# Batch 0 of a cross-attention: low parts on VectorE, score evictions on ScalarE, late rows normalised in two groups

## What was changed

In batch 0 GpSimd no longer subtracts low parts; VectorE does all eight, and asks for each three chunks ahead of the scores instead of one. ScalarE evicts and scales the scores of the first seven chunks, and VectorE then takes both tiles' maxima in one reduction from SBUF; the last chunk stays as it was. The reciprocal root of batch 1's rows moves from ScalarE and VectorE to GpSimd, and ScalarE loads its Exp table right after its first square root. In the weighing of batches 0 and 1 the two late row tiles are normalised at groups 9 and 11 instead of both at 9.

```diff
-LATE_STATS, LATE_ROOT, LATE_NORM, LATE_TURN, LATE_COPY = 4, 10, 9, 12, 14
+LATE_STATS, LATE_ROOT, LATE_NORM, LATE_TURN, LATE_COPY = 4, 10, [9, 11], 12, 14
-ROOT_FIRST, ROOT_SECOND = [0, 0, 1, 3], [2, 4, 5, 6]
+ROOT_FIRST, ROOT_SECOND = [0, 1, 2, 4], [3, 5, 6, 7]
+ACT_EVICTS = CHUNKS - 1
-ON_POOL = [[1, 3, 5], [2, 4, 6], [2, 4, 6], [2, 4, 6]]
+ON_POOL = [[], [2, 4, 6], [2, 4, 6], [2, 4, 6]]
@@ GpSimd
+                if b == 0:
+                    root(1, FIRST_AT[1], ROOT_FIRST[1])
                 for ch in ON_POOL[b]:
@@ ScalarE
             deviation(0)
+            nc.scalar.activation(act_pause[:, 1:2], zeros[:, 0:1], ACT.Exp)
             setup_copy(0)
...
+                    def scores_evicted(ch):
+                        for t in range(TPB):
+                            act.wait_ge(scores_done, ch * TPB + t + 1 + FIRST)
+                            nc.scalar.activation(scores[t][:, ch * BANK:(ch + 1) * BANK], score_bank(ch, t), ACT.Copy,
+                                                 scale=float(D) ** -0.5).then_inc(scores_out, 1)
...
                         ctx_out(ch)
-                        if b == 0 and ch == SPLIT:
-                            deviation(1)
-                            act.wait_ge(consts, N_CONST)
-                            nc.scalar.activation(act_pause[:, 1:2], zeros[:, 0:1], ACT.Exp)
+                        if b == 0 and ch >= SPLIT:
+                            scores_evicted(ch - SPLIT)
...
                     if b == 0:
+                        for ch in range(CHUNKS - SPLIT, ACT_EVICTS):
+                            scores_evicted(ch)
+                        act.wait_ge(consts, N_CONST)
                         setup_copy(1)
@@ VectorE
-            def normalise(s):
+            def normalise(s, rows=None):
                 two = slice(2 * s, 2 * s + 2)
-                if s < 2:
+                if s == 0:
                     dve.wait_ge(sd_ready, FIRST_AT[s])
                     then(nc.vector.reciprocal(rstd[:, two], sd[:, two]))
                 else:
                     dve.wait_ge(rstd_ready, ROOT_FIRST[s])
-                for t in range(2 * s, 2 * s + 2):
+                for t in rows or range(2 * s, 2 * s + 2):
...
                     if b == 0:
                         ctx_low(b, 0)
                         queries_low(0)
+                        for ch in range(1, SPLIT):
+                            ctx_low(b, ch)
                     for ch in range(CHUNKS):
-                        if ch + 1 < CHUNKS and ch + 1 not in ON_POOL[b]:
-                            ctx_low(b, ch + 1)
-                        for t in range(TPB):
+                        ahead = ch + (SPLIT if b == 0 else 1)
+                        if ahead < CHUNKS and ahead not in ON_POOL[b]:
+                            ctx_low(b, ahead)
+                        if b == 0 and ch < ACT_EVICTS:
+                            dve.wait_ge(scores_out, (ch + 1) * TPB + FIRST)
+                            both = region_s[:, :].rearrange("p (t k) -> p t k", t=TPB)[:, :, ch * BANK:(ch + 1) * BANK]
+                            then(nc.vector.tensor_reduce(cmax[:, :, ch], both, axis=X_AXIS, op=ALU.max))
+                        for t in range(TPB if b > 0 or ch >= ACT_EVICTS else 0):
...
-                        if b < 2 and g == LATE_NORM:
-                            normalise(b + 2)
+                        if b < 2 and g in LATE_NORM:
+                            at = (b + 2) * TPB + LATE_NORM.index(g)
+                            normalise(b + 2, range(at, at + 1))
```

## What the kernel has to compute

```python
x = x + xattn(layernorm(x), ctx)      # below
x = x + local_attn(layernorm(x))      # 16 heads, windows of 64
x = x + moe(layernorm(x))             # 8 experts, top 2

def xattn(h, ctx):
    bf = h @ w1.T + b1
    attn = softmax(bf @ ctx.T / sqrt(256))           # 256 x 4096 per batch
    return concat([h, attn @ ctx]) @ w2.T + b2
```

## Where the time went without the edit

| what | value |
| --- | --- |
| median of 3 runs | 601.02 us (598.97 to 601.5) |
| the profiled execution's own time | 599.96 us |
| its span | 598.2 us |
| PE busy | 571.6 us (96%) |
| DVE busy | 414.6 us (69%) |
| ACT busy | 332.5 us (56%) |
| POOL busy | 254.5 us (43%) |

### Profiler output for the unedited kernel

How to read it: one execution, slowest core, us unless ns; L and a number is a source line. 1 busy time by engine, 2 the same in 40 slices (tenths; PEclk the granted TensorE clock), 3 DMA queues, 4 the chain that set the end, 5 groups by cost and what they waited for, 6 DMA issues and landing times.

```text
span 598.2 us, 9977 instructions
## 1 busy us (share of the span) xinstructions
PE 571.6 (96%) x3765; PEld 487.6 (82%) x3765; DVE 414.6 (69%) x701; ACT 332.5 (56%) x564; POOL 254.5 (43%) x259
## 2 busy tenths in 40 slices
PE   7799999999999999989999989999999999999995
PEld 5589988998799889967676867888888888888884
DVE  3866686668656865579888688676767676777761
ACT  4337535753476455628766827565647474747450
POOL 6366347534742484334544620333333333333212
PEclk9999999999999999999999989999999999999998
DMA  8993086008600200000002966999999999999642
GB/s 291 424 413 157 1 329 233 1 2 324 239 1 2 71 1 2 1 1 1 2 2 75 397 260 240 339 323 342 332 345 329 339 333 354 337 343 323 226 154 88
DMA packets 25166, 119.27 MB, mean 199 GB/s; under 512 B 2640, under 2 KB 8912, under 8 KB 14096
## 3 DMA queue, kind: packets, MB, share of 16 engines
q1 hardware_dynamic: 20752, 112.48, 49.9%
q0 software_dynamic: 4368, 6.16, 5.3%
HBM read 113.52 MB, written 6.42 MB: 200 GB/s over the span
## 4 chain that ended last, share of the span: by engine, by line
PE 80%; DVE 11%; ACT 2%; issue 2%; POOL 2%; DMA 2%; POOLq 0%; SPq 0%; DVEq 0%; ACTq 0%
PE psum L1653 20%; PE psum L1430 14%; PE psum L1670 13%; PE psum L1384 12%; PE psum L1290 11%; PE psum L1346 2%; DVE head_max L963 2%; DVE region_a L968 1%; DMA region_w<-ctx_cols_dram 1%; PE psum L1528 1%; POOL wide_low L562 1%; DVE wide_low L985 1%; PE psum L1312 1%; PE psum L1392 1%; PE psum L1502 1%
## 5 line engine op out<-in xcount | busy, mean ns | idle before, releaser
L677 ACT ACTIVATE wide_high<-region_a 128x1024 fp32r<-128x1024 f32 (+1 forms) x104 | 105.2, 1011 | 97.7 <-PE psum L1653 90.2
L1120 DVE TENSOR_TENSOR wide_low<-region_a,wide_high 128x1024 fp32r<-128x1024 f32 x92 | 112.4, 1224 | 58.2 <-ACT wide_high L677 58.2
L1670 PE MATMUL psum<-region_a,region_w 128*128 128x256 f32 x368 | 83.3, 379 | 0.0
L1430 PE MATMUL psum<-turned_high,wide_low 128*128 128x256 f32 x256 | 78.6, 307 | 2.9 <-DVE turned_low L1046 2.4
L1046 DVE TENSOR_TENSOR turned_low<-psum,turned_high 128x512 fp32r<-128x512 f32 x64 | 43.7, 690 | 54.2 <-ACT turned_high L677 54.1
L1653 PE MATMUL psum<-wide_low,turned_high 128*128 128x512 f32 x184 | 78.2, 425 | 0.2 <-DVE turned_high L1222 0.2
L1670 PEld LDWEIGHTS psum<-region_a,region_w 128*128 128x128 f32 x368 | 69.7, 190 | 10.0
L1653 PE MATMUL psum<-wide_high,turned_low 128*128 128x512 f32 x184 | 72.5, 394 | 0.0
L1430 PE MATMUL psum<-turned_high,wide_high 128*128 128x256 f32 x256 | 72.2, 282 | 0.0
L1430 PE MATMUL psum<-turned_low,wide_high 128*128 128x256 f32 x256 | 72.1, 282 | 0.0
L1653 PE MATMUL psum<-wide_high,turned_high 128*128 128x512 f32 x184 | 72.1, 392 | 0.0
(11 more groups left out here) (223 smaller groups left out, 1196.3 us busy)
## 6 DMA issues: line engine op xcount, KB each, us to landing
region_a<-up_weights_dram SPq DMA_DIRECT2D x23, 2048.0 KB, 9.1
region_a<-down_weights_dram SPq DMA_DIRECT2D x23, 1024.0 KB, 7.3
region_w<-ctx_cols_dram SPq DMA_DIRECT2D x32, 512.0 KB, 9.3
region_a<-ctx_dram SPq DMA_DIRECT2D x16, 1024.0 KB, 12.2
third_weights<-third_weights_dram SPq DMA_DIRECT2D x1, 1035.0 KB, 26.0
residual<-x_dram SPq DMA_DIRECT2D x4, 256.0 KB, 7.8
sums_by_token<-residual SPq DMA_DIRECT2D x2, 512.0 KB, 9.5
normed_rows<-region_s SPq DMA_DIRECT2D x4, 256.0 KB, 6.6
```

The lines of the kernel that those rows point to most:

```text
L677: return nc.scalar.activation(dst, src, ACT.Copy)
L1120: nc.vector.tensor_tensor(w_lo[:, k % RING], group_of(k), w_hi[:, k % RING].bitcast(F32), ALU.subtract).then_inc(low_ready, 1)
L1430: last = nc.tensor.matmul(bank[6 + c][:, 0:NTOK], v[:, value_slot(b, g), k, c * P:(c + 1) * P], p[:, g % 2, k, :], start=g == 0 and k == 0 ...
L1670: last = nc.tensor.matmul(to[:, 0:D], hidT[n][:, ic * P:(ic + 1) * P], rows, start=ic == 0, stop=ic == IC - 1)
```

## Forecast, written ahead of the run

The prediction took TensorE to set the end of batch 0's score phase, at 2.7 us per undisturbed chunk. Gains of 5.7 us there and 1.8 us in the weighing, 7.5 us off 601.0, gave 593.5 us, range 591.0 to 597.5.

## On the chip

Run time went down by 1.5%.

| | before | after |
| --- | --- | --- |
| median (range) | 600.85 us (598.97 to 601.5, 4 runs) | 590.79 us (590.48 to 591.01, 4 runs) |
| the profiled execution's own time | 599.96 us | 590.69 us |
| first to last score matmul of batch 0, by their starts | 28.62 us | 22.13 us |

The ratio is 0.9849, with a 95% interval of 0.9825 to 0.9872. The change takes 1.5% off.

What follows compares the result with a forecast made beforehand.

Steps and rivals of the forecast that it cites:

- the waits and the slow chunk: Batch 0 scores: TensorE's two waits for VectorE low parts, 4.3 us, plus a chunk at clock 0.64, 2.0 us; together 6.3 us.
- the look-ahead and GpSimd's absence together: Batch 0 scores: after the change VectorE is three chunks ahead and GpSimd no longer works beside it; no separate sizes.
- The score phase: Batch 0, first to last score matmul: 6.3 us of waits and slow chunk, less 0.6 us, net gain 5.7 us.
- its last maxima: End of batch 0's scores: statistics and normalising leave VectorE late, so 0.6 us is taken off the gain.
- The late rows: Weighing of batches 0 and 1: normalising one late row at a time saves 0.9 us per batch, 1.8 us in all.
- 0.2 us of wait per batch: Weighing of batches 0 and 1: TensorE's wait left after splitting the late rows, down from 1.1 us per batch.
- The load: Batch 0 scores, per chunk: ScalarE 2.26 us, VectorE 2.6 us, both under TensorE's 2.7 us, VectorE only just.
- The slower case: Batch 0 scores: VectorE's chain over 3.6 us a chunk loses 8 us; about 601 or 602 us; no own chance given.

## Afterwards

### Why the prediction was right, and where its sizes were off

**The main cause.** Before the change, two operations of VectorE, a chunk's low part and the normalising of batch 1's rows, stood for 4.0 us in all while GpSimd subtracted low parts. VectorE worked only one chunk ahead, so TensorE waited 4.3 us behind them, and the chunk after the second wait ran at a granted clock of 0.64 and took 4.7 instead of 2.7 us. With only GpSimd's low parts of batch 0 given to VectorE, the kernel before took 593.7 us beside 599.0, and the score phase went from 28.62 to 22.93 us. One of two cures brings most of it, and both are not needed: with GpSimd at work as before, but VectorE three chunks ahead (and the smaller moves of the root and the table load), the phase took 23.69 us. The whole change gives 22.13 us. The forecast had the waits and the slow chunk, but not why VectorE was late: it named the look-ahead and GpSimd's absence together, without saying which takes the waits away, and nothing in it speaks of operations that stand.

**The score phase: predicted 5.7 us, measured 6.5.** The forecast added the waits and the slow chunk, 6.3 us, and that was near. It then took off 0.6 us because VectorE would be late with its last maxima. This step failed. ScalarE's first two exponentials, one of each row tile, before, then after:

```profile
40.44 0.72 ACT L722 ACTIVATE region_s<-region_s,neg_max 128x512 f32<-128x512 f32 x1 [4.43 <-DVE neg_max L1034]
...
41.81 0.72 ACT L722 ACTIVATE region_s<-region_s,neg_max 128x512 f32<-128x512 f32 x1 [0.55 <-DVE neg_max L1034]
```

```profile
34.52 0.72 ACT L732 ACTIVATE region_s<-region_s,neg_max 128x512 f32<-128x512 f32 x1 [1.80 <-DVE neg_max L1052]
...
35.33 0.72 ACT L732 ACTIVATE region_s<-region_s,neg_max 128x512 f32<-128x512 f32 x1
```

VectorE was late: the first exponential came 0.6 us after the last score matmul began (34.52 against 33.93), where it came at once before (40.44). But the weighing also needs the second row tile, and its exponential came 1.40 us after that matmul began, against 1.37 us before. From the last score matmul to the first of the weighing it took 4.74 us, against 4.71.

**The late rows: predicted 1.8 us, measured 2.3.** With both rows put back behind group 9, the changed kernel took 593.06 instead of 590.79 us. The forecast left 0.2 us of wait per batch, a term for which it gave no row. The pair's 2.1 us was for the most part standing time behind GpSimd: apart, the two rows took 0.76 and 0.41 us, and TensorE no longer waited.

**The load.** The forecast of 2.6 us a chunk on VectorE was near: a low part takes 1.22 and a maximum 1.22 us. (The 1.37 us that it took for a low part was a mean over the whole execution, the held 3.09 us among them.) With the evictions put back on VectorE, TensorE waited for banks and the kernel took 592.78 us, so moving them to ScalarE is worth 2.0 us; with GpSimd at work it is worth less, 1.5 us of the score phase (23.69 against 22.21). The slower case, VectorE's chain at over 3.6 us a chunk, did not come about.

**The total.** The predicted 7.5 us compares with 9.3 us between the two profiled executions and 10.06 us between the medians. The score phase missed 0.8 us of it and the late rows 0.5. Some of the rest is likely the kernel before: its runs spread from 596.98 to 601.64 us, with medians of 600.85, 599.00 and 599.53 us in three comparisons. The spread goes with the granted clock: of its 14 later executions, the four with a span of 595.2 to 595.9 us had a mean clock of 0.994, the three of 599.4 to 599.9 us had 0.986 or 0.987 (one does not fit, 597.8 us at 0.995). The changed kernel's four lay at 588.7 to 589.2 us with 0.991 to 0.994. So the slow chunk may well have been shorter or missing in some executions of the kernel before; only one of them was traced, and this is not shown. The measured 590.79 us lies 0.2 us under the low end of the range, 591.0.

**What stays open.** The slow clock was not tried by itself. The trace of the kernel before shows that TensorE had stood twice, for 2.0 and 2.2 us, ahead of the stretch at 0.64. In every variant the waits among the chunks were at most 0.5 us, and the granted clock stayed at 1.00 through the score phase. Nor were the root on GpSimd and the earlier table load tried by themselves; GpSimd off alone leaves 0.8 of the 6.5 us for them, the look-ahead and ScalarE's evictions together.

### What to carry to other kernels

An operation whose duration is two or three times its usual one may not have run slowly but stood: put the other engine's timeline beside it and see whether it ends shortly after the other does, by no more than its own usual length. Such a hold costs nothing by itself; it costs when the engine that holds the chain has only one step of slack, so either take the rival off or work further ahead, and measure each alone before doing both: with the rival off, work put ahead can delay what stands behind it in the same queue (24.20 against 22.93 us here). Before subtracting a lateness at the end of a phase, check which of two parallel results the next phase waits for last.

### What the runs showed of the hardware

- Standing time of VectorE behind GpSimd is recorded as busy time. VectorE's low part took 1.22 us alone, 3.09 us beginning 2.00 us before GpSimd's end, and 2.17 us beginning 1.09 us before it: each time it ended about 1.1 us after GpSimd.
- The hold goes the other way, too: before the change GpSimd's low part of 128x512 began at 35.70, 0.11 us after a low part of VectorE that ended at 36.81, and took 2.26 us where it takes 1.29.
- The normalising of rows in SBUF was held as well (2.11 and 2.91 us a pair against 0.74; a single row tile 2.58 us against 0.41). A maximum over 1,024 elements in SBUF was not: 1.22 us with GpSimd beside it for its whole length.
- The Trainium skill, page "SBUF — State Buffer", section "Who interferes with whom", says that VectorE and GpSimd share one pair of ports, that the later of two operations which need it stands for the whole of the earlier, and that a reduction never contends on this chip. The traces agree on the standing, by the numbers of the three points above; the ports themselves no run here shows.
- Behind TensorE's two waits before the change, one chunk ran at a mean granted clock of 0.64, with both levels (1.2 and 2.4 GHz) in its stretch; its matmuls took up to 0.63 us against 0.39 elsewhere, which made 2.0 us of the gain between the two profiled executions.
